# Second attention and last dense stage of a four-stage network: two parts joined, or one part

## The chip, the cores and the metric

The kernel runs on one core of a Trainium2 chip. The metric is the device time in microseconds (us) of one execution. Engines are named as in the profile: PE is TensorE's matmuls, PEld its weight loads, DVE is VectorE, ACT is ScalarE, POOL is GpSimd, SP is SyncE. Every engine runs its own list of instructions in order and waits on semaphores that the other engines raise.

## The reference

Two layers, each an attention followed by a mixture of experts, with a residual around every part and a layer norm ahead of it, over 2 x 2048 rows of 256 features. This case touches the last two parts only.

```
# second attention: time mixing with a decaying sum over the rows
k = relu(xk @ Wk.T);  r = xr @ Wr.T              # xk, xr: each row mixed with the row before it, 352 hidden
s_t = decay * s_(t-1) + k_t                      # per hidden feature, along the sequence
y = (r * s) @ Wv.T
x = x + layernorm(y) * gamma + beta

# last dense experts: 8 experts of 64 hidden features, the top 2 of each row
gate = softmax over the two largest of (xn @ router.T), zero for the other experts
h = silu(xn @ w1) * (xn @ w3) * gate             # 8 * 64 = 512 hidden features in 4 pieces of 128
x = x + h @ w2
```

## The kernel before

`x` stays in the on-chip memory: 32 tiles of 128 rows by 256 features. A block is four tiles (512 rows), so there are `NB` = 8 blocks. In the second attention a block's tiles alternate between the two sequences (`tile_of`, p * 16 + 4i); in the dense stages block b is simply tiles 4b to 4b + 3.

`macaron_kernel` calls three parts one after the other: `ffn1("ffn1a", ...)`, `attn1(...)` and `ffn1("ffn1b", ...)`. Each part opens an `nc.Block` with one body per engine. At the end of a block all engines join; then GpSimd clears the semaphores of the scopes that close there (`Scope.__exit__`, L162), and at the start of the next block it writes a mark (`Opened.pool`, L2008) for which the other engines wait.

Within a part the blocks are software-pipelined by `staged`: round w runs the body with blocks w + 2, w + 1, w, w - 1 and w - 2, those outside 0 to 7 left out. Rounds 0, 1 and the last ones are written out, those between run in a hardware loop. The order on each engine is the order of the code; there is no planner.

Attention (`attn1`), round w: norm of block w + 2, mixing of w + 1, key and receptance matmuls (`keys`, L2791 and L2796) and scan (L2667) of block w, projection (`down`, L2806) of block w - 1 with its layer norm (`y_moments` L2684, `y_norm` L2632 to L2639 on GpSimd, `y_normed` L2748 on ScalarE), and scale and add to `x` (`scale_y` L2695, `add` L2703) of block w - 2. Rounds 8 and 9 hold only the projection of block 7, its norm, and its scale and add. In the last rounds `attn1` already starts the dense stage's `DenseFirst` for block 0: norm, transposes (`pe_turn`), router scores (`pe_score`) and their copy (`act_keep_raw`, L2058), and VectorE's moments of block 1.

Dense stage (`ffn1`), round w: moments of block w + 2; norm, transposes (L279), the two copies out of PSUM (`act_turned` L2046, `act_turned16` L2052) and scores of block w + 1; of block w the turned scores (`turn_scores` L2349, `keep_logits` L2294) and the gates (top 2, `diff` L2198, `tanh` L2319, one-hot products, `split`), turned by TensorE (L2356); of block w - 1 the four pieces of up-projection (`up` L2366, with `keep_ab` L2301 and L2303 on ScalarE), the gate spread over the hidden features (`spread` L2375) and the product (`hidden` L2235, L2240); of block w - 2 the down-projection (`down` L2385) and the add to `x` (L2246), in two halves. SP stores a block once it is added (L2140). Round 0 holds no up-projection but that of piece 0 at its end.

In `ffn1a` the blocks 4 to 7 of `x` are summed by accumulating transfers on GpSimd's queue (`combine.pool_add`).

Of the kernel before, what the change touches and what calls it, by code (L numbers as in the profile page):

```python
# [15 lines left out]
P = 128  # L16
D = 256
# [100 lines left out]
def staged(eng, body, n, start=0, written_out=False):  # L118


    def peeled(rounds):
        for w in rounds:
            body(*(number(b) if 0 <= b < n else None for b in range(w + 2, w - 3, -1)))
# [1953 lines left out]
def ffn1(nc, name, x, con, ew, first, ps_a, opened, combine=None, x_out=None, load_next=None, following=None):  # L2077

    with Scope(nc, name) as sc:
        ps_t, ps_r = first.ps_t, first.ps_r
        ps_g = sc.psum("ps_g", [2 * E1, 2 * BN], BF16)
        ps_b = sc.psum("ps_b", [P, 512])
        ps_c = sc.psum("ps_c", [P, 512])
        ps_y = sc.psum("ps_y", [P, BT // 2, D])  # L2090
        ln, xb, raw_t = first.ln, first.xb, first.raw_t
        raw_made, raw_kept, xb_made, b_made, logits_made, logits_kept = (
            first.raw_made, first.raw_kept, first.xb_made, first.b_made, first.logits_made, first.logits_kept)
        w1, w3, w2, pick, ident16 = ew.w1, ew.w3, ew.w2, ew.pick, ew.ident16
        logits = sc.sb("logits", [P, 2, BT, E1])
        top = sc.sb("top", [P, BT, 8])
        top_u = sc.sb("top_u", [P, BT, 8], U32)
        top_at = sc.sb("top_at", [P, BT, 8])
        diff = sc.sb("diff", [P, BT])
        waiter = sc.sb("waiter", [P, 1])  # L2100
        part = sc.sb("part", [P, 2, BT])
        hot = sc.sb("hot", [P, 2, BT, E1])
        gate = sc.sb("gate", [P, BT, E1])
        split = sc.sb("split", [P, BT, 2 * E1], BF16)
        gate_t = sc.sb("gate_t", [2 * E1, BN], BF16)
        b16 = sc.sb("b16", [P, NM1, BN], BF16)
        silu = sc.sb("silu", [P, NM1, BN], BF16)
        prod = sc.sb("prod", [P, 2, BN], BF16)
        h = sc.sb("h", [P, 2, NM1, BN], BF16)
        names = ("g_step diff_made part_made split_made "  # L2110
                 "g_turned g_kept a_made a_kept ab_kept prod_made c_made h_made y_made y_added stored")
        (g_step, diff_made, part_made, split_made,
         g_turned, g_kept, a_made, a_kept, ab_kept, prod_made, c_made, h_made, y_made, y_added, stored) = (
             sc.sem(n) for n in names.split())
        wide = [P, BT, E1]
        G_STEPS = 10

        def tile_of(j):
            return lambda t: j[0] * BT + t

        opened.count += 1
        with nc.Block(no_gpsimd_drain=True) as block:
            @block.sync
            def _(sp):
                opened.wait(sp)
                if combine:
                    combine.sp(2)
                    combine.sp(3)
                    sp.wait_ge(ln.transposed, 1)
                    combine.sp_base(4)  # L2130
                    combine.sp_base(5)
                    for b in (6, 7):
                        sp.wait_ge(combine.sum_step[b - 2], 32)
                        combine.sp_base(b)
                    if load_next:
                        load_next()
                if x_out is not None:
                    with sp.Fori(0, NB) as b:
                        sp.wait_ge(y_added, 2 * b + 2)
                        sp.dma_start(x_out[:, ds(b * BT, BT), :], x[:, ds(b * BT, BT), :]).then_inc(stored, 16)  # L2140
                    sp.wait_ge(stored, 16 * NB)

            @block.gpsimd
            def _(pool):
                opened.pool()
                if combine:
                    ln.pool(number(1))
                    ln.pool(number(2))
                    combine.pool_add(4, 1)
                    combine.pool_add(5, 1)  # L2150
                    combine.pool_add(4, 2)
                    combine.pool_add(5, 2)
                    combine.pool_add(4, 3)
                    ln.pool(number(3))
                    combine.pool_add(5, 3)
                    combine.pool_add(6, 1)
                    combine.pool_add(7, 1)
                    ln.pool(number(4))
                    combine.pool_add(6, 2)
                    combine.pool_add(7, 2)  # L2160
                    ln.pool(number(5))
                    combine.pool_add(6, 3)
                    combine.pool_add(7, 3)
                    ln.pool(number(6))
                    ln.pool(number(7))
                else:
                    each(pool, ln.pool, NB, 2)
                if following:
                    following.pool_first()

            @block.vector
            def _(dve):
                opened.wait(dve)
                v = nc.vector

                def stepped(b, n):

                    dve.wait_ge(g_step, G_STEPS * b + n)

                def gates(j, part_no):  # L2180

                    b, p, i = j
                    if part_no == 0:
                        after(dve, g_step, G_STEPS * b)
                        dve.wait_ge(logits_kept, b + 1)
                        v.memset(waiter[:], 0.0)
                        for t in range(BT):
                            ins = v.max(top[:, t, :], logits[:, p, t, :])
                        ins.then_inc(g_step, 1)
                    elif part_no == 1:  # L2190
                        stepped(b, 1)
                        v.memset(waiter[:], 0.0)
                        for t in range(BT):
                            ins = v.max_index(top_u[:, t, :], top[:, t, :], logits[:, p, t, :])
                        ins.then_inc(g_step, 1)
                    elif part_no == 2:
                        stepped(b, 2)
                        v.tensor_tensor(diff[:], top[:, :, 1], top[:, :, 0], ALU.subtract).then_inc(diff_made, 1)  # L2198
                        v.tensor_copy(top_at[:], top_u[:]).then_inc(g_step, 1)
                    elif part_no == 3:  # L2200
                        stepped(b, 3)
                        for r in range(2):
                            ins = v.tensor_tensor(hot[:, r],
                                                  con[:, C_IOTA:C_IOTA + E1].unsqueeze(1).to_broadcast(wide),
                                                  top_at[:, :, r].unsqueeze(2).to_broadcast(wide), ALU.is_equal)
                        ins.then_inc(g_step, 1)
                    elif part_no == 4:
                        dve.wait_ge(part_made, b + 1)
                        v.tensor_scalar(part[:], part[:], 0.25, 0.25, ALU.mult, ALU.add).then_inc(g_step, 3)
                    elif part_no == 7:  # L2210
                        stepped(b, 7)
                        for r in range(2):
                            ins = v.tensor_tensor(hot[:, r], hot[:, r],
                                                  part[:, r, :].unsqueeze(2).to_broadcast(wide), ALU.mult)
                        ins.then_inc(g_step, 1)
                    elif part_no == 8:
                        stepped(b, 8)
                        v.tensor_tensor(gate[:], hot[:, 0], hot[:, 1], ALU.add).then_inc(g_step, 1)
                    elif part_no == 9:
                        stepped(b, 9)  # L2220
                        after(dve, g_turned, b)
                        v.tensor_copy(split[:, :, 0:E1], gate[:]).then_inc(g_step, 1)
                    else:
                        stepped(b, 10)
# [28 lines left out]
                def work(j2, j1, j0, je, jy):  # L2253
                    for m in range(NM1):
# [3 lines left out]
                        if je:  # L2258
                            hidden(je, m, 0)
# [674 lines left out]
```

## Time and profile before

| | us |
|---|---|
| median of 3 runs (lowest, highest) | 1056.75 (1055.28, 1057.07) |
| profiled execution, its own time | 1058.43 |
| span of the profiled execution | 1056.6 |
| last attention part, from its mark to its last add | 816.6 to 959.4 |
| last dense part, from its mark to the end | 960.5 to 1056.6 |

The page's first lines, and from its 40 slices those of the two engines, the clock and the DMA:

```profile
PE 933.2 (88%) x5414; PEld 581.2 (55%) x5432; DVE 698.0 (66%) x2510; ACT 550.1 (52%) x1066; POOL 381.8 (36%) x464
...
PE   6999699998999799989998998946986999994886
...
DVE  4688433327887578864797423177886899964885
...
PEclk9999799998999999999899999976997999996998
DMA  9868988965442362114427888769900000000112
```

A slice is 26.4 us; each digit is the busy share in tenths, for PEclk the granted clock in tenths of full speed. The lists of rows below come from the same execution; times in them count from the start of the span.

### The profile page before, as it was taken

How to read it: one execution, taken by the hardware profiler on the slowest of the kernel's cores; microseconds unless marked ns; L12 is line 12 of the kernel's file. 1: busy time of each engine (PE TensorE's matmuls, PEld its weight loads, DVE VectorE, ACT ScalarE, POOL GpSimd, SP SyncE). 2: the span in 40 equal slices, each digit the busy share in tenths (PEclk: the TensorE clock that was granted, in tenths of full speed). 3: DMA queues.
4: the chain of work that ended last, by engine and by line, in shares of the span. 5: the costliest groups of instructions: out<-in, count | busy, mean ns of one | idle time of the engine just before them, and what ended most of it. 6: DMA issues, size and time to landing. Idle time of an engine off the chain costs nothing. (4 is left out here: it accounts for less than half of the span.)

```text
span 1056.6 us, 17608 instructions
## 1 busy us (share of the span) xinstructions
PE 933.2 (88%) x5414; PEld 581.2 (55%) x5432; DVE 698.0 (66%) x2510; ACT 550.1 (52%) x1066; POOL 381.8 (36%) x464
## 2 busy tenths in 40 slices
PE   6999699998999799989998998946986999994886
PEld 4756566655566467656756666532443565652442
DVE  4688433327887578864797423177886899964885
ACT  6722133334666866659322333235885555445893
POOL 3105768740000122322007788613211465531110
PEclk9999799998999999999899999976997999996998
DMA  9868988965442362114427888769900000000112
GB/s 321 320 226 294 180 193 211 215 130 191 135 158 75 140 230 105 74 49 144 180 66 154 170 239 199 112 217 233 204 0 1 1 1 0 0 1 1 42 40 80
DMA packets 77738, 140.74 MB, mean 133 GB/s; under 512 B 16433, under 2 KB 47521, under 8 KB 75553
## 3 DMA queue, kind: packets, MB, share of 16 engines
q1 hardware_dynamic: 60576, 111.28, 30.4%
q0 software_dynamic: 17088, 28.58, 17.3%
q8 instruction: 34, 0.56, 0.2%
q14 instruction: 40, 0.32, 0.1%
HBM read 82.17 MB, written 58.72 MB: 133 GB/s over the span
## 5 line engine op out<-in xcount | busy, mean ns | idle before, releaser
L740 POOL DMA_INDIRECT ffn_sums<-ffn0a_xT,ffn0a_into x40 | 62.5, 1562 | 19.9 <-issue 9.8
L740 POOL DMA_INDIRECT ffn_sums<-ffn0b_xT,ffn0b_into x40 | 62.7, 1567 | 14.2 <-issue 10.4
L2366 PE MATMUL main_ps_k<-dense_first_xb,main_w 128*128 128x512 bf16 x112 | 36.6, 398 | 19.4 <-ACT ffn1a_silu L2301 9.6
L2791 PE MATMUL main_ps_k<-mixing_first_xk,mixing_wk 128*128 128x512 f32 (+1 forms) x96 | 47.0, 613 | 4.2 <-POOL main_opened_mark L2008 4.2
L1196 DVE TENSOR_TENSOR ffn0a_h<-ffn0a_sg,ffn0a_ps_b 128x160 f32<-128x160 f32 x32 | 10.3, 321 | 54.0 <-ACT ffn0a_sg L1031 53.9
L1196 DVE TENSOR_TENSOR ffn0b_h<-ffn0b_sg,ffn0b_ps_b 128x160 f32<-128x160 f32 x32 | 10.3, 321 | 53.1 <-ACT ffn0b_sg L1031 53.0
L2796 PE MATMUL attn_ps_r<-mixing_first_xr,mixing_wr 128*128 128x512 f32 (+1 forms) x96 | 45.3, 594 | 0.0
L2806 PE MATMUL attn_ps_y<-mixing_wv,attn_out 128*128 128x256 f32 (+1 forms) x192 | 43.0, 379 | 1.2 <-ACT attn_yn L2748 1.2
L1822 DVE COPY_PREDICATED main_spare<-attn_attend_causal,attn_attend_ps_a 128x1024 f32<-128x1024 int32 x32 | 39.8, 1297 | 5.9 <-issue 5.9
L891 PE MATMUL ffn0b_ps_b<-main_x,ffn0b_h 128*32 128x256 f32 (+2 forms) x144 | 43.5, 403 | 0.0
L891 PE MATMUL ffn0a_ps_b<-main_x,ffn0a_h 128*32 128x256 f32 (+2 forms) x144 | 43.5, 403 | 0.0
L869 PE MATMUL ffn0a_ps_b<-ffn0a_early,main_x 128*128 128x160 f32 x256 | 42.4, 310 | 0.0
L869 PE MATMUL ffn0b_ps_b<-ffn0b_early,main_x 128*128 128x160 f32 x256 | 41.3, 305 | 1.0 <-DMA main_x<-w_experts 0.6
L2806 PEld LDWEIGHTS attn_ps_y<-mixing_wv,attn_out 128*128 128x128 f32 (+1 forms) x192 | 36.4, 190 | 9.5 <-issue 3.3
L869 PEld LDWEIGHTS ffn0a_ps_b<-ffn0a_early,main_x 128*128 128x128 f32 x256 | 37.7, 195 | 5.4 <-issue 4.2
L869 PEld LDWEIGHTS ffn0b_ps_b<-ffn0b_early,main_x 128*128 128x128 f32 x256 | 36.6, 190 | 6.4 <-issue 3.8
L259 POOL TENSOR_TENSOR attn_head_ln_ve<-attn_head_ln_moments,attn_head_ln_eps 128x4 f32<-128x4 f32 x8 | 2.2, 276 | 98.2 <-DVE attn_head_ln_moments L235 98.2
L2667 DVE TENSOR_TENSOR_SCAN attn_st<-mixing_keep,mixing_first_carry,attn_kr 128x512 f32<-128x512 f32 (+1 forms) x24 | 31.5, 1313 | 9.3 <-ACT attn_kr L2741 9.2
L439 POOL DMA_INDIRECT ffn0a_early<-ffn_rows,ffn0a_token x10 | 12.6, 1256 | 61.0 <-issue 60.7
L1798 POOL TENSOR_TENSOR attn_attend_state_m<-attn_attend_state,attn_attend_heads 128x256 f32<-128x256 f32 x15 | 10.9, 727 | 65.2 <-DVE attn_attend_state L1843 65.2
L439 POOL DMA_INDIRECT ffn0b_early<-ffn_rows,ffn0b_token x10 | 11.4, 1136 | 63.9 <-DVE ffn0b_token L424 61.5
L1041 ACT ACTIVATE ffn0b_xT<-ffn0b_ps_b,ffn0b_scale 128x256 f32<-128x256 f32 x40 | 18.9, 473 | 27.5 <-PE ffn0b_ps_b L891 26.2
(500 smaller groups left out, 2619.0 us busy)
## 6 DMA issues: line engine op xcount, KB each, us to landing
main_x<-w_experts SPq DMA_DIRECT2D x16, 1536.0 KB, 6.9
main_spare<-ffn_sums SPq DMA_DIRECT2D x20, 1024.0 KB, 5.5
ffn_sums<-main_lent SPq DMA_DIRECT2D x36, 512.0 KB, 6.0
ffn_sums<-main_x SPq DMA_DIRECT2D x28, 512.0 KB, 3.7
main_x<-ffn_sums POOLq DMA_DIRECT2D x12, 512.0 KB, 7.1
ffn_rows<-ffn0a_early SPq DMA_DIRECT2D x8, 512.0 KB, 9.3
main_spare<-ffn_sums SPq DMA_DIRECT2D x8, 512.0 KB, 4.6
ffn_rows<-ffn0b_early SPq DMA_DIRECT2D x8, 512.0 KB, 3.1
```

What stands on the lines that cost most here:

```text
L439: self.nc.gpsimd.indirect_dma_start(out=rows[:, a, :], out_offset=None, in_=table[:, :], in_offset=IndirectOffsetOnAxis(ap=self.token[:, g ...
L740: g.indirect_dma_start(out=sums[:, :], out_offset=IndirectOffsetOnAxis(ap=into[:, at, j:j + 1], axis=0), in_=ys[:, n % NY, :], in_offset=N ...
L869: ins = mm(ps_b[:, p, j * CAP:(j + 1) * CAP], we[:, r, n, j, k * F:(k + 1) * F], xgT[:, k, e // ME % 2, e % ME].rearrange("p a b -> p (a b)"),
L891: ins = mm(ps_b[row:row + m, 2 + piece % 2, 0:D], eh[:, p, at:at + m], we[:, r, n, 2, :], start=True, stop=True)
L1041: s.activation(ys[:, n % NY, :], ps_b[:, 2 + n % 2, 0:D], ACT.Copy, scale=scale[:, g, j:j + 1]).then_inc(piece_kept, 1)
L1196: v.tensor_tensor(eh[:, p, :], esg[:, p, :], ps_b[:, p, CAP:2 * CAP], ALU.mult).then_inc(eh_made, 1)
L1822: vec.copy_predicated(att[:, p, s].rearrange("p (r n) i -> p r n i", n=2), causal[:].unsqueeze(1).unsqueeze(1).to_broadcast([P, 4, 2, P]), ...
L2366: ins = mm(ps[:], wt[:, k, m * P:(m + 1) * P], xb[:, p, k, :], start=k == 0, stop=k == KD - 1)
L2667: v.tensor_tensor_scan(st[0:rows, m % 2], keep[0:rows, m:m + 1].to_broadcast([rows, BN]), kr[0:rows, m % 2], carry[0:rows, p, m:m + 1], AL ...
L2791: ins = mm(ps_k[0:rows, m % 2], wk[:, k, at:at + rows], xk[:, p, k, :], start=k == 0, stop=k == KD - 1)
L2796: ins = mm(ps_r[0:rows, m % 2], wr[:, k, at:at + rows], xr[:, p, k, :], start=k == 0, stop=k == KD - 1)
L2806: ins = mm(ps_y[:, t, :], out[0:rows, p, m, t * P:(t + 1) * P], wv[0:rows, m, :], start=m == 0, stop=m == NMH - 1)
```

## The change

The body of `ffn1` becomes a function `dense_stage` that returns one function per engine, with the same instructions. `ffn1` (now for `ffn1a` alone) opens a block around them. `attn1` takes the functions of the last dense stage into its own block: there is one block, without a join, clears or a mark between. Each engine's list runs the attention's rounds to round 7 and then a hand-written order, in which the rest of the attention (rounds 8 and 9) and the dense stage's round 0 (on VectorE also round 1) are interleaved. Four PSUM banks (`ps_four`) are held for the whole of both parts. New waits: `spread(0, 0)` for the last `yn` (its PSUM bank was the projection's), VectorE's moments for the attention's add to their block, and VectorE ahead of the loop for all adds. The scopes of the attention, of the mixing and of the dense stage now close at the end of the kernel. The lines of the first dense stage's transfers are carried over as they are.

```diff
+def one_round(body, n, w):
+    body(*(number(b) if 0 <= b < n else None for b in range(w + 2, w - 3, -1)))
+
+def staged(eng, body, n, start=0, stop=None, written_out=False):
...
-    peeled(range(n - 2, n + 2))
+    peeled(range(n - 2, n + 2 if stop is None else stop))
...
+def dense_stage(nc, sc, x, con, ew, first, ps_a, ps_four, combine=None, x_out=None, load_next=None, following=None,
+                tail=None):
+    ps_g = ps_four[0:2 * E1, 0].bitcast(BF16)
+    ps_b, ps_c, ps_y = ps_four[:, 1], ps_four[:, 2], ps_four[:, 3].rearrange("p (t d) -> p t d", d=D)
...
+        def moments(j):
+            if tail and isinstance(j[0], int):
+                dve.wait_ge(tail.x_added, tail.added_with(j[0]))
...
+        def spread(j, m):
+            c = NM1 * j[0] + m
+            if tail and isinstance(c, int) and c == 0:
+                pe.wait_ge(tail.yn_made, NB)
...
+    return sync, gpsimd, vector, scalar, tensor
...
+class Tail:
+    def added_with(self, b):
+        return 2 * (b % (NB // 2)) + b // (NB // 2) + 1
...
-        ps_r = sc.psum("ps_r", [P, 2, 512])
-        ps_y = sc.psum("ps_y", [P, BT, D])
+        ps_r = ps_four[:, 0:2]
+        ps_y = ps_four[:, 2:4].rearrange("p n (t d) -> p (n t) d", d=D)
...
                 staged(pool, work, NB)
+                dense_gpsimd(pool)
...
-                staged(dve, work, NB)
+                staged(dve, work, NB, stop=NB)
+                begin, gates, dense_moments, dense_work = dense_vector(dve)
+                scale_y(number(NB - 2))
+                for n in (0, 1, 2):
+                    gates(number(0), n)
+                add(number(NB - 2))
+                y_moments(number(NB - 1))
+                for n in (3, 4, 7, 8, 9, 10):
+                    gates(number(0), n)
+                dense_moments(number(2))
+                one_round(dense_work, NB, 1)
+                scale_y(number(NB - 1))
+                add(number(NB - 1))
+                dve.wait_ge(x_added, NB)
+                staged(dve, dense_work, NB, start=2)
...
-                staged(act, work, NB)
+                staged(act, work, NB, stop=NB)
+                begin, keep_logits, tanh, dense_work = dense_scalar(act)
+                keep_logits(number(0))
+                dense.act_apply(number(1), 0)
+                dense.act_apply(number(1), 1)
+                tanh(number(0))
+                dense.act_turned(number(1))
+                dense.act_turned16(number(1))
+                dense.act_keep_raw(number(1))
+                y_normed(number(NB - 1))
+                staged(act, dense_work, NB, start=1)
...
-                staged(pe, work, NB)
+                staged(pe, work, NB, stop=NB)
+                begin, turn_scores, gates, up, dense_work = dense_tensor(pe)
+                pe.wait_ge(dense.raw_kept, 1)
+                turn_scores(number(0))
+                down(number(NB - 1))
+                up(number(0), 0)
+                dense.pe_turn(number(1))
+                dense.pe_score(number(1))
+                gates(number(0))
+                staged(pe, dense_work, NB, start=1)
```

## Rows read from the trace of the kernel before

**Rows 1.** Windows: stretch, length, busy of PE, PEld, DVE, ACT, POOL; clock; DMA.
```profile
951.00:960.50 9.50, 0.19 (x1) 0.00 (x0) 4.25 (x11) 1.93 (x4) 1.55 (x5) 0.64 0.00 0
960.50:969.00 8.50, 3.90 (x29) 2.96 (x31) 4.29 (x33) 4.89 (x11) 1.61 (x5) 0.50 0.01 2
969.00:979.00 10.00, 8.06 (x49) 3.49 (x50) 6.29 (x33) 8.32 (x18) 0.00 (x0) 0.91 0.00 0
...
989.00:999.00 10.00, 8.80 (x67) 4.66 (x65) 8.94 (x44) 9.07 (x20) 1.64 (x4) 1.00 0.17 55
```

**Rows 2.** Timeline, end of the attention: start, length, engine, line, operation [idle before].
```profile
945.49 0.28 ACT L2058 ACTIVATE dense_first_raw_t<-main_ps_k 128x128 f32<-128x128 f32 x1
945.76 5.43 PE L2806 MATMUL attn_ps_y<-mixing_wv,attn_out 128*128 128x256 f32 x24 [1.20 <-ACT attn_yn L2748]
...
954.60 0.20 POOL L2639 TENSOR_TENSOR attn_y_shift<-attn_y_mean,attn_rstd 128x4 f32<-128x4 f32 x1
954.84 1.93 ACT L2748 ACTIVATE attn_yn<-attn_ps_y,attn_y_shift,attn_rstd 128x256 f32<-128x256 f32 x4 [7.76 <-POOL attn_y_shift L2639]
956.80 1.23 DVE L2695 TENSOR_TENSOR attn_yg<-attn_yn,mixing_gamma 128x1024 f32<-128x1024 f32 x1 [3.73 <-ACT attn_yn L2748]
958.13 1.23 DVE L2703 TENSOR_TENSOR main_x<-main_x,attn_yg 128x1024 f32<-128x1024 f32 x1
...
960.61 0.47 PE L2349 MATMUL main_ps_k<-main_con,dense_first_raw_t 128*128 128x128 f32 x1 [9.43 <-POOL main_opened_mark L2008]
```

**Rows 3.** Timeline, prologue of the last dense stage.
```profile
966.18 1.02 ACT L2046 ACTIVATE dense_ln_xT<-main_ps_t 128x1024 f32<-128x1024 f32 x1 [2.08 <-PE main_ps_t L279]
967.10 1.02 ACT L2052 ACTIVATE dense_first_xb<-main_ps_t 128x1024 bf16<-128x1024 f32 x1
...
970.90 0.59 ACT L2301 ACTIVATE ffn1b_silu<-main_ps_k 128x512 bf16<-128x512 f32 x1
```

**Rows 4.** Timeline, rounds 1 and 2, at the full clock.
```profile
975.19 1.07 PE L279 MATMUL main_ps_t<-main_con,dense_ln_xn 128*128 128x128 f32 x8 [0.26 <-issue]
...
979.09 0.59 PE L2366 MATMUL ffn1b_ps_b<-dense_first_xb,main_w 128*128 128x512 bf16 x2
979.22 0.57 ACT L2311 ACTIVATE ffn1b_gate_t<-ffn1b_ps_g 16x512 bf16<-16x512 bf16 x1
979.52 0.27 PE L2349 MATMUL main_ps_k<-main_con,dense_first_raw_t 128*128 128x128 f32 x1
979.99 0.60 ACT L2301 ACTIVATE ffn1b_silu<-main_ps_k 128x512 bf16<-128x512 f32 x1
```

**Rows 5.** Timeline, rounds 2 to 4.
```profile
981.48 0.20 POOL L319 TENSOR_TENSOR dense_ln_shift<-dense_ln_neg_mean,dense_ln_rstd 128x4 f32<-128x4 f32 x1
982.24 0.16 DVE L2198 TENSOR_TENSOR ffn1b_diff<-ffn1b_top 128x4 f32<-128x4 f32 x1
983.76 0.20 ACT L2319 ACTIVATE ffn1b_part<-ffn1b_diff 128x4 f32<-128x4 f32 x1
...
991.52 0.20 POOL L319 TENSOR_TENSOR dense_ln_shift<-dense_ln_neg_mean,dense_ln_rstd 128x4 f32<-128x4 f32 x1
991.86 1.09 ACT L2037 ACTIVATE dense_ln_xn<-main_x,dense_ln_shift,dense_ln_rstd 128x256 f32 x2
...
1001.89 1.09 ACT L2037 ACTIVATE dense_ln_xn<-main_x,dense_ln_shift,dense_ln_rstd 128x256 f32 x2
```

**Rows 6.** Timeline, GpSimd beside VectorE in the attention's loop.
```profile
850.48 1.27 DVE L2667 TENSOR_TENSOR_SCAN attn_st<-mixing_keep,mixing_first_carry,attn_kr 128x512 f32<-128x512 f32 x1
850.57 1.18 POOL L2528 TENSOR_TENSOR mixing_first_neg_mean<-mixing_ln_moments,mixing_first_minus 128x4 f32<-128x4 f32 x1
```

**Rows 7.** Windows, dense TensorE work at the lower clock in another stage.
```profile
514.00:520.00 6.00, 6.00 (x14) 3.42 (x14) 2.37 (x7) 3.14 (x4) 0.00 (x0) 0.50 0.72 254
```

**Rows 8.** Chain that ended last: semaphore clears on GpSimd's queue at the join.
```profile
959.67 0.11 POOLq L162
...
960.32 0.07 POOLq L162
```

More of the change, by code:

```diff
@@ L2074, in pe_score @@
         ins.then_inc(self.raw_made, 1)
-def ffn1(nc, name, x, con, ew, first, ps_a, opened, combine=None, x_out=None, load_next=None, following=None):
-    with Scope(nc, name) as sc:
[L2086 to L2119, printed above, removed]
@@ L2125, in _ @@
                 opened.wait(sp)
[L2126 to L2141, printed above, removed]
+                sync(sp)
             @block.gpsimd
@@ L2145, in _ @@
                 opened.pool()
[L2146 to L2169, printed above, removed]
+                gpsimd(pool)
             @block.vector
@@ L2173, in _ @@
                 opened.wait(dve)
[L2174 to L2224, printed above, removed]
-                        v.tensor_tensor(split[:, :, E1:2 * E1], gate[:], split[:, :, 0:E1], ALU.subtract)\
-                            .then_inc(split_made, 1)
@@ L2242, in add @@
-                def add(j, half):
-                    b, p, i = j
-                    dve.wait_ge(y_made, 2 * b + half + 1)
-                    rows = x[:, ds(b * BT + half * (BT // 2), BT // 2), :]
-                    v.tensor_tensor(rows, ps_y[:], rows, ALU.add).then_inc(y_added, 1)
-                def moments(j):
-                    if combine and j[0] in combine.summed:
-                        dve.wait_ge(combine.sum_step[j[0]], 16 * (NTAB - 1))
-                    ln.dve_moments(j, tile_of(j))
@@ L2280, in _ @@
-                if combine:
-                    combine.dve(number(1), 0)
-                    combine.dve(number(1), 1)
-                    moments(number(1))
-                staged(dve, work, NB, written_out=combine is not None)
+                begin, gates, moments, work = vector(dve)
+                begin()
+                staged(dve, work, NB, written_out=True)
             @block.scalar
@@ L2335, in _ @@
-                if combine:
-                    first.act_turned(number(0))
-                    first.act_turned16(number(0))
-                    ew.cast_constants()
-                    first.act_keep_raw(number(0))
+                begin, keep_logits, tanh, work = scalar(act)
+                begin()
                 staged(act, work, NB)
@@ L2370, in spread @@
-                def spread(j, m):
-                    c = NM1 * j[0] + m
-                    pe.wait_ge(g_kept, j[0] + 1)
-                    after(pe, h_made, c)
-                    mm(ps_c[:], pick[0:2 * E1, m, :], gate_t[:], start=True, stop=True).then_inc(c_made, 1)
-                def down(j, half):
-                    b, p, i = j
-                    pe.wait_ge(h_made, NM1 * (b + 1))
-                    if half or isinstance(b, int):
-                        after(pe, y_added, 2 * b + half)
-                    for t in range(BT // 2):
-                        for m in range(NM1):
-                            ins = mm(ps_y[:, t, :], h[:, p, m, (half * (BT // 2) + t) * P:][:, 0:P], w2[:, m, :],
-                                     start=m == 0, stop=m == NM1 - 1)
-                    ins.then_inc(y_made, 1)
@@ L2420, in _ @@
-                if combine:
-                    first.pe_turn(number(0))
-                    first.pe_score(number(0))
-                    pe.wait_ge(ew.constants_cast, 1)
+                begin, turn_scores, gates, up, work = tensor(pe)
+                begin()
                 staged(pe, work, NB)
-                if following:
-                    following.ln.pe(number(1))
+                following.ln.pe(number(1))
 HID = 352
@@ L2613, in attn1, with _ @@
         NMH = len(MH)
+        tail = Tail(x_added, yn_made, out_made)
+        sync, dense_gpsimd, dense_vector, dense_scalar, dense_tensor = dense_stage(
+            nc, more, x, con, ew, dense, ps_k[:, 1], ps_four, x_out=x_out, tail=tail)
         opened.count += 1
         with nc.Block(no_gpsimd_drain=True) as block:
+            @block.sync
+            def _(sp):
+                opened.wait(sp)
+                sync(sp)
             @block.gpsimd
```

440 lines of the change are left out of this document (303 added, 137 removed).

## The prediction

> **What bounds the kernel now.** I began with the page's 40 slices. In the 37th, which begins at 951 us, TensorE's busy share and granted clock both fall, with no transfers there. So I asked for the stretches around that point. Between two dense stretches lie 18 us with TensorE almost idle: 0.19 us busy of 9.5, then 3.90 of 8.5 at a granted clock of 0.50, the lower of its two levels [rows 1]. No transfer is under way there. The timeline shows why. The attention's last projection ends at 945.76 + 5.43 = 951.19. Behind it comes a chain with one engine at a time: moments on VectorE, GpSimd's norm until 954.80, ScalarE's `yn` until 956.77, VectorE's scale and add until 958.13 + 1.23 = 959.36. Then come the join and the semaphore clears, and TensorE starts the dense stage at 960.61 after 9.43 us of waiting for the mark [rows 2]. What follows is the dense stage's prologue, again a serial chain. Its end I take at the first silu of block 0, 970.90 [rows 3]. From there the rounds repeat every 1001.89 − 991.86 = 10.03 us [rows 5], with all three engines about 90% busy [rows 1], so a gain must come from ahead of 970.90.
>
> **Part 1: the handover.** The dense prologue needs nothing of the last attention block, so the change lays it under that block's tail. I follow the new order, with durations at the full clock.
> - The scores of block 0 are kept at 945.49 + 0.28 = 945.77 [rows 2], as before.
> - TensorE: `turn_scores` 0.27 [rows 4], then the projection `down(7)` 5.43, then `up(0,0)`: two pairs of matmuls, a pair every 979.52 − 979.09 = 0.43 [rows 4], so 0.86; then the transposes of block 1, 1.07 [rows 4].
> - ScalarE: `act_turned` and `act_turned16`, 967.10 − 966.18 + 1.02 = 1.94 [rows 3]; `keep_raw` 0.28; the moved `y_normed(7)` 1.93 [rows 2]; then `gate_t` and the logits, 979.99 − 979.22 = 0.77 until the silu [rows 4].
>
> Sum: 0.27 + 5.43 + 0.86 + 1.07 + 1.94 + 0.28 + 1.93 + 0.77 = 12.55, so the silu starts at 945.77 + 12.55 = 958.3 instead of 970.90: **12.6 us earlier**.
>
> Beside that chain, at no cost while the cover holds: GpSimd's shift for `y_normed(7)`, which before came 954.80 − 951.19 = 3.61 after the projection [rows 2]. The projection now ends at 945.77 + 0.27 + 5.43 = 951.47, so the shift is there at 955.1, and ScalarE wants it at 955.6. VectorE did 4.25 + 4.29 us between 951 and 969 [rows 1], of which the scale and add (2.46) move behind round 1. The other 6.08 would end at 951.47 + 6.08 = 957.6 even if none of the gate arithmetic ran under the projection; `gate_t` wants it then. Uncovered, either costs the chain one for one. The added wait of `spread(0, 0)` for `yn_made` has only TensorE's round 1 behind it and is met at 957.6, ahead of the silu. The new wait of VectorE for `x_added` follows its own add. SP's output loop is unchanged and first wanted in round 2.
>
> **Part 2: TensorE's clock.** Before, TensorE stopped at 951.19, and the mean of 0.64 over 951 to 960.5 puts the fall near 953.7. A mean of 0.91 over 969 to 979 puts the rise near 970.8, when round 1 began [rows 1]. So round 1 then ran at the full level. Now TensorE has from 953.4 to 958.3 only short bursts (scores, gate transposes, one turn), and I expect the fall there too, with the rise some us into round 1. From the silu (970.90) to the transposes (975.19 [rows 4]) were 4.3 us, with ten matmuls of 512 columns in them at 0.215: 2.15 us, 4.3 at the lower level. With 0.7 for the silu and its wake-up the transposes start 0.7 late, and part of their 1.07 at the lower level makes it **1.1 us lost**. Bounds: 0 without a fall, and 3.0, half of the six dense microseconds that one earlier stretch ran at 0.50 [rows 7].
>
> **Part 3: the scale and add behind round 1.** They put 959.36 − 956.80 = 2.56 us [rows 2] into VectorE's queue ahead of `gates(2)`. In round 2 the logit difference of block 2 ended at 982.24 + 0.16 = 982.40 and ScalarE took it at 983.76 [rows 5]: 1.36 of slack, so ScalarE, and TensorE behind it, come 1.2 late. VectorE idles about 1.1 of 10 us per round [rows 1] and is then still 1.5 late with the next moments. GpSimd's next shift ended at 991.72 and ScalarE used it at 991.86 [rows 5], 0.14 of slack, so 1.4 late. I take **1.4 us lost**; bounds 0 and 2.56.
>
> In that place a GpSimd instruction runs beside VectorE's scale. A 0.2 us GpSimd operation took 1.18 us beside a VectorE scan over two SBUF operands [rows 6], ending with it. The shift of block 3 (981.48 [rows 5]) would so end with the scale, near 981.0 + 1.23 = 982.3, 0.6 after 981.68. That is less than the 1.2 already counted at ScalarE's next step, so it adds nothing. If the add went ahead of it too, it would end near 983.6, and 1.9 instead of 1.2 would be lost: 0.7 more. The Trainium skill ("SBUF — State Buffer", section "SBUF: two separate sides") speaks for such holds: VectorE and GpSimd share a port pair under an exclusive lock, and the loser blocks for a whole instruction; the trace agrees, with 1.18 for 0.2, and by that rule alone the sum stays as it is, since one instruction's hold is covered.
>
> **Part 4: the join.** It goes with part 1. Its semaphore clears (four, from 959.67 to 960.32 + 0.07 [rows 8]) don't go: those scopes now close behind the last store, where nothing covers them: **0.7 us lost**; bounds 0 and 1.2, the whole stretch from 959.36 to TensorE's start at 960.61 [rows 2].
>
> The accumulating transfers that the title names are already there before, on GpSimd's queue in the first dense stage; the diff carries their lines over unchanged: 0. Banks and tiles change names and addresses, not instructions: 0.
>
> **Sum.** 12.6 − 1.1 − 1.4 − 0.7 = 9.4 us. The profiled execution's own time is 1058.43 (span 1056.6), 1.68 above the median of the three runs. It gives 1049.0 for a profiled run and 1056.75 − 9.4 = **1047.4 us** for the median.
>
> **Rivals.**
> 1. The prices stay covered: the clock doesn't fall and VectorE catches up. Then 12.6 − 0.7 = 11.9, 1044.9 us. For it: the bursts are dense up to 953.4. Against: 983.76 − 982.40 is not enough slack. Chance 0.14.
> 2. Every price at its upper bound: 12.6 − 3.0 − 2.56 − 1.2 = 5.8, less the 0.7 of a longer GpSimd hold: 5.1, 1051.6 us. For it: ScalarE, VectorE and TensorE are all near 90%, so a delay is hardly regained. Chance 0.20.
> 3. Slower: the clock falls and stays at the lower level through whole rounds. A round holds 8.80 us of TensorE work [rows 1], 17.6 at that level, 7.6 more than now. Without my own clock term the gain is 10.5, eaten after 1.4 rounds; three such rounds give 1056.75 − 10.5 + 22.8 = 1069.1 us. Against: in the rounds TensorE pauses about a microsecond at a time and the clock is 1.00 [rows 1]; even the longest dense stretch at 0.50 lasted little over 6 us [rows 7]. The Trainium skill ("TensorE: Matmul & The Clock Gate", "HAM oscillation — how this bites in real kernels") warns of bursts that each start cold after a wait; the rounds of this trace don't show it. Chance 0.03.
> 4. It doesn't overlap: some wait in the new order still holds round 1 behind the last add. Then only the join (1.2) goes and the clears (0.7) come back: 1056.2 us. For it: four hand-written orders must mesh. Against: I found no such wait. Chance 0.05.
>
> **The numbers.** Forecast 0.58, in 1045.5 to 1049.5. A measurement here can tell 0.2%, some 2 us, from no change. Faster: the forecast with rivals 1 and 2, 0.92; same: rival 4, 0.05; slower: rival 3, 0.03. The range of 1044.0 to 1051.5 goes from rival 1, with a microsecond of scatter, to rival 2.
>
> **What would show it.** After: silu of block 0 near 958.3 (part 1); granted clock below 1 between about 956 and 964, and full in round 2 (part 2); ScalarE's `part` of round 2 waiting about a microsecond for VectorE, and GpSimd's shift of block 3 ending with the scale (part 3); four clears more at the end (part 4); rounds of 10.0 us from round 3. A round-1 silu later than 961, a round 2 over 12.5 us, or any later round over 10.5 us would make the prediction wrong.

## The result and the profile after

The changed kernel took 1050.96 us (median of 5 runs, 1050.45 to 1051.34) beside 1057.07 us for the kernel before (5 runs, 1055.28 to 1060.67): a ratio of 0.9933, 95% interval 0.9911 to 0.9956. That is faster by more than the 0.2% that can be told: 6.1 us gained where 9.4 were expected. The time lies inside the whole range of 1044.0 to 1051.5, but outside the 1045.5 to 1049.5 that the forecast itself was given; it is 3.6 us above the forecast of 1047.4 and only 0.6 below rival 2 (1051.6). Timed twice more, as e8 and e11 below, the same kernel gained 7.3 and 10.1 us. The profiled execution took 1051.34 us, its span 1049.5 us (before: 1058.43 and 1056.6).

The two executions had reached ScalarE's last table load at 945.69 us (after) and 945.79 us (before), so I count every later stage from that load. The first view is the timeline of the handover after; it answers to [rows 2 to 4] (start, length, engine, line, operation, and in brackets the idle time before it and its releaser).

```profile
945.69 1.28 ACT L2846 ACT_TABLE_LOAD   x1
945.73 0.33 PE L2341 MATMUL main_ps_k<-main_con,dense_first_raw_t 128*128 128x128 f32 x1 [1.27 <-ACT dense_first_raw_t L2063]
945.89 5.37 PE L2886 MATMUL main_ps_four<-mixing_wv,attn_out 128*128 128x256 f32 x24
...
951.96 1.04 PE L284 MATMUL main_ps_t<-main_con,dense_ln_xn 128*128 128x128 f32 x8
953.03 1.02 ACT L2051 ACTIVATE dense_ln_xT<-main_ps_t 128x1024 f32<-128x1024 f32 x1 [3.70 <-PE main_ps_t L284]
953.96 1.02 ACT L2057 ACTIVATE dense_first_xb<-main_ps_t 128x1024 bf16<-128x1024 f32 x1
...
954.68 0.20 POOL L2694 TENSOR_TENSOR attn_y_shift<-attn_y_mean,attn_rstd 128x4 f32<-128x4 f32 x1
954.86 0.28 ACT L2063 ACTIVATE dense_first_raw_t<-main_ps_k 128x128 f32<-128x128 f32 x1
955.01 1.95 ACT L2818 ACTIVATE attn_yn<-main_ps_four,attn_y_shift,attn_rstd 128x256 f32<-128x256 f32 x4
...
956.81 0.57 ACT L2301 ACTIVATE ffn1b_gate_t<-main_ps_four 16x512 bf16<-16x512 bf16 x1
...
957.36 0.57 ACT L2291 ACTIVATE ffn1b_silu<-main_ps_k 128x512 bf16<-128x512 f32 x1
```

The last projection (L2886) is now followed by dense work without a join, and the first silu starts at 957.36 instead of 970.90 [rows 3]. What came of it is in the windows after, which answer to [rows 1] (stretch, length, busy of PE, PEld, DVE, ACT, POOL, granted clock, DMA).

```profile
951.00:957.00 6.00, 3.12 (x34) 2.03 (x32) 4.64 (x26) 3.96 (x8) 2.11 (x7) 0.99 0.00 0
957.00:963.70 6.70, 5.62 (x15) 2.00 (x16) 3.56 (x23) 5.71 (x14) 0.95 (x2) 0.50 0.00 1
963.70:974.00 10.30, 7.46 (x52) 3.25 (x51) 8.95 (x40) 7.36 (x16) 2.13 (x4) 1.00 0.01 2
974.00:980.80 6.80, 6.38 (x25) 3.46 (x30) 4.90 (x18) 4.71 (x8) 0.00 (x0) 0.50 0.00 1
980.80:982.70 1.90, 1.90 (x26) 1.14 (x26) 1.86 (x9) 0.86 (x2) 1.17 (x3) 1.00 0.00 0
989.50:999.50 10.00, 8.80 (x63) 4.43 (x64) 9.03 (x43) 8.89 (x20) 1.59 (x4) 1.00 0.16 54
```

Ahead of round 3 the granted clock is at its lower level (0.50, 1.2 GHz) twice: for 6.8 us in round 1, which was forecast, and for another 6.8 us in round 2, which was not. Rounds 3 to 6 are as before. Round 2 in the timeline of after, from `turn_scores` of one round to that of the next:

```profile
967.54 0.28 PE L2341 MATMUL main_ps_k<-main_con,dense_first_raw_t 128*128 128x128 f32 x1
...
968.97 1.22 DVE L2751 TENSOR_TENSOR attn_yg<-attn_yn,mixing_gamma 128x1024 f32<-128x1024 f32 x1
...
969.50 0.74 POOL L324 TENSOR_TENSOR dense_ln_shift<-dense_ln_neg_mean,dense_ln_rstd 128x4 f32<-128x4 f32 x1
...
970.29 1.22 DVE L2759 TENSOR_TENSOR main_x<-main_x,attn_yg 128x1024 f32<-128x1024 f32 x1
970.38 1.09 ACT L2042 ACTIVATE dense_ln_xn<-main_x,dense_ln_shift,dense_ln_rstd 128x256 f32 x2 [1.28 <-POOL dense_ln_shift L324]
...
973.44 0.20 ACT L2331 ACTIVATE ffn1b_part<-ffn1b_diff 128x4 f32<-128x4 f32 x1 [1.01 <-DVE ffn1b_top_at L2188]
...
974.78 1.97 PE L284 MATMUL main_ps_t<-main_con,dense_ln_xn 128*128 128x128 f32 x8
...
982.73 0.27 PE L2341 MATMUL main_ps_k<-main_con,dense_first_raw_t 128*128 128x128 f32 x1
```

It takes 982.73 − 967.54 = 15.19 us; before it took 10.73. ScalarE's `part` (L2331) waits 1.01 us for VectorE, and the transposes (L284) take 1.97 us at the lower level instead of 1.07 at the full one [rows 4].

At the end of the span the semaphore clears on GpSimd's queue (count, shortest/median/longest in ns, first and last start), first after, then before:

```profile
L167 POOLq EVENT_SEMAPHORE_RANGE_CLEAR  x10: 45/90/286, 1048.2 to 1049.4; - x10
```

```profile
L162 POOLq EVENT_SEMAPHORE_RANGE_CLEAR  x6: 45/92/286, 1055.8 to 1056.5; - x6
```

The stages, all read from the timelines (us):

| stage | before | after | gained | forecast |
|---|---|---|---|---|
| table load to first silu | 25.11 | 11.67 | 13.44 | 12.6 |
| first silu to round 2 | 8.62 | 10.18 | −1.56 | −1.1 |
| round 2 | 10.73 | 15.19 | −4.46 | −1.4 |
| rounds 3 to 6 | 40.07 | 40.07 | 0.00 | 0 |
| from there to the last add | 21.87 | 21.70 | 0.17 | 0 |
| last add to the end | 4.41 | 5.00 | −0.59 | −0.7 |
| sum | 110.81 | 103.81 | 7.00 | 9.4 |

Where most of the missing gain went is the third line. The 0.17 of the fifth isn't the change's. From the start of round 7 to the last add takes 21.02 or 21.03 us in the nine profiles whose clock falls only after the last add, and 21.70 to 22.52 in the five where it falls ahead of it, before and after among them. So lengths that run to the end differ by up to 1.5 us between executions with the same rounds. The widest pair are two more profiles of the changed kernel, e8 (first) and e12, from round 7 to the last add, columns as above:

```profile
1020.71:1043.23 22.52, 17.64 (x89) 7.89 (x88) 14.09 (x46) 9.44 (x20) 0.00 (x0) 0.89 0.21 71
```

```profile
1018.02:1039.05 21.03, 16.15 (x89) 7.30 (x88) 14.09 (x46) 9.44 (x20) 0.00 (x0) 1.00 0.22 76
```

### The profile page after: what moved, and what is told of

The parts are those of the page before. It is cut to its first block and busy times, and to the rows that moved or that the text cites. A ratio compares the mean times of both kernels' runs of the same rounds, so it can differ in the third digit from the quotient of the medians.

```text
span 1049.5 us, 17589 instructions
## 1 busy us (share of the span) xinstructions
PE 934.9 (89%) x5412; PEld 581.0 (55%) x5432; DVE 698.6 (67%) x2510; ACT 549.8 (52%) x1066; POOL 381.6 (36%) x463
## 5 line engine op out<-in xcount | busy, mean ns | idle before, releaser
L2876 PE MATMUL main_ps_four<-mixing_first_xr,mixing_wr 128*128 128x512 f32 (+1 forms) x96 | 45.2, 593 | 0.0
L2886 PE MATMUL main_ps_four<-mixing_wv,attn_out 128*128 128x256 f32 (+1 forms) x192 | 42.9, 379 | 0.0
L2886 PEld LDWEIGHTS main_ps_four<-mixing_wv,attn_out 128*128 128x128 f32 (+1 forms) x192 | 36.4, 190 | 8.1 <-issue 3.3
L2358 PE MATMUL main_ps_four<-dense_first_xb,main_w 128*128 128x512 bf16 x126 | 40.1, 400 | 0.1
```

Of the source, the lines that this page charges most:

```text
L2358: ins = mm(ps[:], wt[:, k, m * P:(m + 1) * P], xb[:, p, k, :], start=k == 0, stop=k == KD - 1)
L2876: ins = mm(ps_r[0:rows, m % 2], wr[:, k, at:at + rows], xr[:, p, k, :], start=k == 0, stop=k == KD - 1)
L2886: ins = mm(ps_y[:, t, :], out[0:rows, p, m, t * P:(t + 1) * P], wv[0:rows, m, :], start=m == 0, stop=m == NMH - 1)
```

## The experiments

All start from the changed kernel. Stage lengths are those of one profiled execution of each, counted from the last table load; "lower" is how long the granted clock was at 0.50 in rounds 1 and 2, read from half-microsecond windows. The ratio is to the kernel before, timed on the same chip.

| run | ratio, 95% interval | round 1 | lower | round 2 | lower | load to end |
|---|---|---|---|---|---|---|
| the changed kernel | 0.9933 (0.9911–0.9956) | 12.34 | 6.8 | 15.19 | 6.8 | 103.81 |
| e1_no_scale_add | 0.9883 (0.9855–0.9910) | 13.77 | 10.2 | 10.73 | 0 | 100.08 |
| e2_busy_round1 | 0.9856 (0.9830–0.9883) | 10.73 | 0 | 12.39 | 0 | 98.74 |
| e3_busy_round2 | 0.9922 (0.9891–0.9953) | 13.74 | 10.2 | 12.41 | 0 | 101.81 |
| e5_between | 0.9903 (0.9874–0.9933) | 12.36 | 6.8 | 10.73 | 0 | 98.68 |
| e6_between_busy | 0.9906 (0.9875–0.9936) | 11.27 | 0 | 10.73 | 0 | 97.57 |
| e7_one_after_other | 0.9995 (0.9966–1.0024) | – | – | 10.73 | 0 | 109.38 |
| e8_after_again | 0.9925 (0.9897–0.9953) | 11.35 | 3.4 | 12.39 | 0 | 100.85 |
| e9_scale_between_busy | 0.9900 (0.9858–0.9941) | 10.74 | 0 | 11.27 | 0 | 98.40 |
| e10_add_on_gpsimd | 0.9899 (0.9857–0.9940) | 11.99 | 0 | 10.75 | 0 | 98.26 |
| e11_after_look | 0.9905 (0.9873–0.9937) | 13.76 | 10.2 | 12.39 | 0 | 101.73 |
| e12_after_look | not timed | 11.36 | 3.4 | 12.39 | 0 | 99.35 |
| e13_after_look | not timed | 11.35 | 3.4 | 12.40 | 0 | 100.88 |

Rounds are counted from `turn_scores` to `turn_scores`. The ratios scatter more between chips than most of these stages differ, so the verdicts rest on the stages; the last column holds the 1.5 us of the clock at the end as well. The first silu is 11.67 to 11.68 us after the table load in every row but e7, whose round 1 is left out because its clock had fallen long before.

**Without the scale and add.** The last block's scale and add are left out, so that block of x lacks its attention term.

```diff
-                scale_y(number(NB - 1))
-                add(number(NB - 1))
-                dve.wait_ge(x_added, NB)
+                dve.wait_ge(x_added, NB - 1)
```

> Leaves out the scale and the add of the attention's last block (2.56 us of VectorE behind round 1; block 7 of x goes on without them). A round is counted from one turn of the scores to the next; round 2 takes 15.2 us in the changed kernel and took 10.7 before the change. Theory A (the scale and add cause the whole loss of round 2: they hold GpSimd's shift and VectorE's gates, the gaps that follow let TensorE's clock fall a second time): round 2 near 10.8, no fall in it, about 4.4 us less in all, 1046.6. Rival B (the second fall comes from round 1 having run at the lower level, or from where the clock's changes happen to lie): round 2 stays over 13, and 1.9 us less at most, 1049.

Round 2 is 10.73, as before the change, where every profile of the changed kernel has 12.39 or more: that loss hangs on these two instructions. Whether the second fall of the clock hangs on them too, one execution can't tell (see the changed kernel again, below). Round 1 is 13.77 with the lower level for 10.2 us; it is not the scale and add that bring the clock down there.

**TensorE kept busy in round 1.** Eleven matmuls on data at hand, into a bank that is free then, behind the `turn_scores` of round 1.

```diff
...
             if j0:
                 pe.wait_ge(raw_kept, j0[0] + 1)
                 turn_scores(j0)
+            if tail and je and j0 and isinstance(je[0], int) and je[0] == 0:
+                keep_busy(11, 1)
```

> Adds eleven matmuls of 512 columns (0.215 us each at the full level) to TensorE in the 2.5 us for which it waits ahead of round 1, into PSUM that nobody uses at that time. Scale and add stay. Theory A: the first fall goes, round 1 comes 1.5 us earlier, round 2 still holds the GpSimd hold and VectorE's lag and stays at 13 to 15: 1049.5. Rival B: without the first fall there is no second one, round 2 below 12: 1046.5.

Windows of e2, round 1 and round 2, columns as above:

```profile
958.00:969.00 11.00, 9.56 (x62) 4.21 (x60) 7.98 (x42) 10.75 (x26) 1.60 (x5) 1.00 0.01 2
969.00:981.40 12.40, 9.06 (x65) 4.64 (x66) 11.55 (x51) 9.62 (x20) 2.28 (x5) 1.00 0.00 1
```

The clock stays full, and round 1 is 10.73. The fall is missing in all four kernels that have these matmuls (e2, e6, e9, e10) and is there in all eight profiles without them (e7 apart). So it is TensorE's pause around the first silu (955.53 to 958.08 in the changed kernel, with short bursts ahead of it) that lets the clock fall, and filling the pause is enough to keep it. Round 2 is 12.39 at the full clock, between the two expectations (13 to 15, and below 12): the scale and add cost 1.66 us there by themselves. The timeline of e2 in round 2 has the same two waits as after:

```profile
971.94 1.09 ACT L2042 ACTIVATE dense_ln_xn<-main_x,dense_ln_shift,dense_ln_rstd 128x256 f32 x2 [1.28 <-POOL dense_ln_shift L324]
...
975.00 0.20 ACT L2331 ACTIVATE ffn1b_part<-ffn1b_diff 128x4 f32<-128x4 f32 x1 [1.01 <-DVE ffn1b_top_at L2188]
...
976.34 1.09 PE L284 MATMUL main_ps_t<-main_con,dense_ln_xn 128*128 128x128 f32 x8 [0.22 <-ACT dense_ln_xn L2042]
```

**TensorE kept busy in round 2.** Four such matmuls at each of two places of round 2; TensorE's rounds are written out instead of looped.

```diff
...
+            second = tail and je and isinstance(je[0], int) and je[0] == 1
...
+                if second:
+                    keep_busy(4, 2)
...
-                staged(pe, dense_work, NB, start=1)
+                staged(pe, dense_work, NB, start=1, written_out=True)
```

> Adds twice four such matmuls in round 2, where TensorE waits 0.9 us for ScalarE's silu and 1.1 us for VectorE's product (TensorE's rounds are written out for that, in the same order). Theory A splits the 4.5 us of round 2 into 1.9 of late engines, which stay, and 2.5 of the lower clock, which go: round 2 near 12.6, 1048.5. If the lower clock in round 2 costs nothing by itself, round 2 stays at 15 and the time at 1051.

Round 2 is 12.41 with no fall, the same as in e2 without these matmuls, so filling TensorE's waits there gives back nothing of the 1.66. That they prevented the second fall isn't shown: without them it came in only one of five profiles.

**The scale and add between round 1's own work.** The scale behind the first gate step of round 1 on VectorE, the add behind the second.

```diff
...
-                one_round(dense_work, NB, 1)
-                scale_y(number(NB - 1))
-                add(number(NB - 1))
+                dense_work(*(number(b) if 0 <= b < NB else None for b in (3, 2, 1, 0, -1)),
+                           between={0: lambda: scale_y(number(NB - 1)), 1: lambda: add(number(NB - 1))})
```

> The same instructions as the changed kernel, but VectorE's scale goes into round 1 ahead of the first product with the spread gate, and the add ahead of the second, where VectorE waits 1.4 and 1.1 us for TensorE. Theory A: nothing is left behind round 1, round 2 back to about 10.8 without a fall, 4 us less: 1047. Rival C (VectorE is 90% busy, its 2.5 us must be paid wherever they stand): round 1 longer by what round 2 gains, 1050 to 1051.

Timeline of e5 in round 2, the same instructions as shown for e2:

```profile
975.24 0.20 POOL L324 TENSOR_TENSOR dense_ln_shift<-dense_ln_neg_mean,dense_ln_rstd 128x4 f32<-128x4 f32 x1
975.58 1.09 ACT L2042 ACTIVATE dense_ln_xn<-main_x,dense_ln_shift,dense_ln_rstd 128x256 f32 x2 [0.74 <-POOL dense_ln_shift L324]
...
977.53 0.20 ACT L2333 ACTIVATE ffn1b_part<-ffn1b_diff 128x4 f32<-128x4 f32 x1
...
978.85 1.09 PE L284 MATMUL main_ps_t<-main_con,dense_ln_xn 128*128 128x128 f32 x8 [0.24 <-ACT dense_ln_xn L2042]
```

The shift takes 0.20 again, ScalarE waits 0.74 instead of 1.28 for it and not at all at `part`, and round 2 is 10.73. Round 1, with the same lower stretch as in the changed kernel, stays at 12.36: there the two instructions lie where TensorE is slow and VectorE has room. That VectorE must pay for them wherever they stand is refuted for that round.

**Both cures, and half of one.** e6 joins e2 and e5; e9 is e6 with the add left behind round 1.

> Both cures together: VectorE's scale and add of the last attention block inside round 1 (as in e5_between), and TensorE kept busy in round 1 by eleven matmuls on data at hand (as in e2_busy_round1). Stage lengths are taken from the last table load of ScalarE. Theory (two separate prices: the clock's fall in round 1, and VectorE's queue in round 2): no fall, so round 1 10.7 us, and nothing behind round 1, so round 2 10.7 us; last add at about 92.0 and end at about 97.1 us after the table load, 6.7 less than the changed kernel's 103.8 and 1.6 less than either cure alone; median about 1044 us. Rival (the two prices hide one another: TensorE has slack where VectorE is late): one of the cures is then worth nothing beside the other, and the end stays at 98.7. Rival (VectorE has to pay for 2.4 us somewhere, and in e5_between the slow clock only hid that): round 1 comes to 12 us or more at full clock.

> TensorE kept busy in round 1 as in e2_busy_round1, the scale inside round 1 and only the add (1.22 us) left behind it. At full clock the two together cost round 2 1.66 us (12.39 for 10.73). Theory (VectorE's queue: 2.44 us come in, 0.8 of them fit into slack): 1.22 - 0.8 = 0.4 lost, round 2 11.1 to 11.2 us. Rival (the hold of GpSimd's shift by whichever VectorE instruction runs beside it, with ScalarE's xn behind it): the add holds the shift as the scale did, ScalarE's xn waits the same 1.3 us, and round 2 stays at 12.0 to 12.4 us. Rival (all of it is slack until VectorE is later than ScalarE's 1.4 us): round 2 10.7 us.

e6 ends 97.57 us after the load, the earliest of all, but 0.5 later than expected: without the slow clock the add costs round 1 its 0.54 (11.27 for 10.73). In e9 the scale in round 1 is free (10.74) and the add behind it costs 0.54 as well; rounds 1 and 2 together are 22.00 us in e6 and 22.01 in e9, and their ends differ only by the last stretch. The size expected for e9's round 2 (11.1 to 11.2) came from VectorE's queue; it came out near that (11.27) for the reason of the first rival, as its timeline shows:

```profile
968.88 1.22 DVE L2768 TENSOR_TENSOR main_x<-main_x,attn_yg 128x1024 f32<-128x1024 f32 x1
969.41 0.74 POOL L324 TENSOR_TENSOR dense_ln_shift<-dense_ln_neg_mean,dense_ln_rstd 128x4 f32<-128x4 f32 x1
970.29 1.09 ACT L2042 ACTIVATE dense_ln_xn<-main_x,dense_ln_shift,dense_ln_rstd 128x256 f32 x2 [1.29 <-POOL dense_ln_shift L324]
...
972.24 0.20 ACT L2333 ACTIVATE ffn1b_part<-ffn1b_diff 128x4 f32<-128x4 f32 x1
```

`part` has no wait: one instruction of 1.22 us fits into VectorE's slack. What is late is the shift, held beside the add (0.74 − 0.20 = 0.54), and ScalarE behind it. With two instructions (e2) VectorE is later still: `part` stands 5.90 us behind `turn_scores` in e2, 4.79 in e9, 4.25 in e5. So the hold alone makes `part` 0.54 late, and the queue takes it to 1.65.

In the same set of runs e6 took 1048.69 us and the changed kernel (e8) 1051.80. The intervals of their ratios overlap, so that e6 beats the changed kernel rests on the stages: from the load to round 7, which leaves out the last stretch, 71.59 beside 73.35 to 77.11 in the five profiles of it. Over the kernel before, its ratio (0.9906) is clear by itself.

**No join, but one after the other.** Each engine finishes its attention instructions before its first dense one.

```diff
...
-                staged(pe, work, NB, stop=NB)
+                staged(pe, work, NB)
                 begin, turn_scores, gates, up, dense_work = dense_tensor(pe)
-                pe.wait_ge(dense.raw_kept, 1)
-                turn_scores(number(0))
-                down(number(NB - 1))
...
-                staged(pe, dense_work, NB, start=1)
+                staged(pe, dense_work, NB)
```

> One part without a join, but each engine finishes all its attention instructions before its first dense one, so nothing of the dense prologue lies under the last block's tail. Theory (the gain is the overlap of the prologue, hardly the join): VectorE's gates start behind the last add, about 2.1 us earlier than with the join, so the first silu comes 23.0 us after the table load (25.1 before the change, 11.7 with it), and the end about 109.3 after it, 1.5 less than before the change (2.1 less 0.6 for the clears at the end). Rival (the join itself, with its drain, mark and clears, was what cost): the first silu comes below 15 us. Rival (engines that are free run ahead by themselves, so the written-out order adds little): the first silu comes between 15 and 20.

Its timeline between the last add and the first silu:

```profile
956.85 1.23 DVE L2759 TENSOR_TENSOR main_x<-main_x,attn_yg 128x1024 f32<-128x1024 f32 x1
958.12 0.17 DVE L2177 MAX8 ffn1b_top<-ffn1b_logits 128x8 f32<-128x8 f32 x1
...
960.78 1.94 PE L284 MATMUL main_ps_t<-main_con,dense_ln_xn 128*128 128x128 f32 x8 [10.76 <-issue]
...
967.49 0.59 ACT L2291 ACTIVATE ffn1b_silu<-main_ps_k 128x512 bf16<-128x512 f32 x1
```

The silu starts 22.97 us after the load and the end is at 109.38, where 23.0 and 109.3 were expected, and the time (0.9995) can't be told from before. The missing join is worth 25.11 − 22.97 = 2.1 us, less 0.6 at the end; the other 22.97 − 11.67 = 11.3 are the order in which the instructions are written.

**The add on GpSimd.** e9 with the last add as a GpSimd instruction behind the shift of block 2, and VectorE's rounds written out.

```diff
...
+            ln.pool(number(2))
+            tail.pool_add()
...
+                    g.tensor_tensor(tiles, tiles, yg[:], ALU.add).then_inc(x_added, 1)
```

> TensorE kept busy in round 1, the scale on VectorE inside round 1 as in e9_scale_between_busy, and the last add given to GpSimd behind its shift of block 2; VectorE's rounds from the second on are written out instead of looped. Theory (the 0.54 us that the add costs in round 1 of e6_between_busy, 11.27, or in round 2 of e9_scale_between_busy, 11.27, is VectorE's queue alone): rounds 1 and 2 both 10.73, last add about 92.1 and end about 97.0 us after the last table load. A GpSimd add of this size (the attention's beta) took 2.35 us beside VectorE's moments at their usual 1.40, so VectorE isn't expected to slow. Rival (GpSimd's long add holds up VectorE's operations on SBUF, or comes so late that the shift of block 3 is late): round 1 or round 2 at 11.3 us or more and the end at 97.6 or later.

Timeline of e10 in round 1:

```profile
965.55 2.37 POOL L2729 TENSOR_TENSOR main_x<-main_x,attn_yg 128x1024 f32<-128x1024 f32 x1 [2.56 <-issue]
...
965.93 2.26 DVE L2229 TENSOR_TENSOR ffn1b_prod<-ffn1b_silu,ffn1b_b 128x512 bf16<-128x512 bf16 x1
```

The rival came in. VectorE's product, 0.41 us elsewhere in that round, takes 2.26 and ends just behind GpSimd's add (965.55 + 2.37 = 967.92, the product 968.19). Round 1 is 11.99, worse than with the add on VectorE.

**The changed kernel again.** Four more executions, unchanged, for the second fall.

> The changed kernel once more, for the second fall of the clock, in round 2, which its profile showed (round 1 12.3, round 2 15.2 us). Theory A (the second fall follows from the gap that VectorE's scale and add leave in TensorE's work): it comes again and round 2 is about 15. Theory B (it hangs on where in the stage the first rise lies, which differs from one execution to the next): if round 1 is again 12.3 us (the lower level for 6.8 us), round 2 is about 15 again; if round 1 is 13.7 (10.2 us at the lower level), round 2 is 12.4 without a second fall. Theory C (it was a single event): round 2 is 12.4 whatever round 1 is.

> The changed kernel once more, beside e10_add_on_gpsimd, and a third profile of its clock. So far round 1 followed the time that TensorE spent at the lower level there: none 10.7, 3.4 us 11.35, 6.8 us 12.3, 10.2 us 13.7; and round 2 was 12.39 without a second fall (e8_after_again) and 15.19 with one. Theory (the second fall needs the lower level to end in the second half of round 1): with 3.4 us or less no second fall and round 2 12.4; with 6.8 us round 2 15 again. Rival (a single event): round 2 12.4 with any length.

> As e11_after_look, a fourth profile of the changed kernel: round 1 at 10.7 to 13.8 by the length of the lower level; the theory has round 2 at 15 only where that length is 6.8 us, the rival at 12.4 always.

> A fifth profile of the changed kernel, for the second fall alone. In the four so far the lower level in round 1 lasted 6.8 us (round 2 with a second fall, 15.2), 3.4, 10.2 and 3.4 us (no second fall, 12.39 each). Theory (the second fall needs the 6.8 us): 15.2 if that length comes again. Rival (a single event): 12.4 with any length; another length than 6.8 us tells nothing between them.

Windows of e8: the lower stretch in round 1, the rest of round 1, round 2. The fence after it has the lower stretch and round 2 of e11.

```profile
959.80:963.10 3.30, 3.30 (x8) 0.86 (x9) 1.92 (x12) 3.19 (x9) 0.00 (x0) 0.50 0.00 0
963.30:968.00 4.70, 4.55 (x40) 2.44 (x39) 3.87 (x15) 4.05 (x9) 0.00 (x0) 1.00 0.00 0
968.20:980.60 12.40, 9.24 (x65) 4.62 (x66) 11.56 (x52) 9.54 (x20) 2.36 (x5) 1.00 0.01 2
```

```profile
961.40:971.50 10.10, 8.33 (x22) 3.31 (x23) 4.70 (x29) 7.85 (x18) 1.28 (x3) 0.50 0.00 1
...
973.80:986.20 12.40, 9.23 (x65) 4.53 (x65) 11.55 (x52) 9.21 (x19) 2.35 (x5) 1.00 0.00 1
```

The first fall came in all five executions, with 3.4 us at the lower level three times, 6.8 and 10.2 once each; round 1 follows it (11.35, 12.34, 13.76). The second fall came once in five. The other four have round 2 at 12.39 or 12.40, and gain 9.1 to 11.5 us over the profile before where the first gained 7.0. Up to round 7 that is 8.8 to 11.2 beside 7.4; the rest is the clock at the end.

## Why the prediction was right, and where it missed

- **Part 1, the handover: right in kind, 0.9 us better.** From `keep_raw`'s end to the silu the chain took 957.36 − 945.67 = 11.69 us for 12.55 forecast. `keep_raw` (0.28) was not on the chain: ScalarE ran it between `turned16` and a `yn` that starts as `turned16` ends. And neighbours on one engine overlap: `down` starts 0.16 behind the start of `turn_scores`, `gate_t` 0.15 before the end of `yn`. GpSimd's shift was there at 954.88 (955.1 forecast) and nobody waited for it.
- **Part 2, the clock: right in place, 0.5 short in size.** It fell at 956.9 and rose at 963.7 (956 and 964 forecast); it cost 1.56 us for 1.1. Against e2's 8.57 us from silu to round 2 it cost 0.6 to 3.0 in the five executions, up to the upper of the stated bounds (0 and 3.0). That bound came from six dense microseconds at the lower level; e11 was there for 10.2, 8.33 busy of 10.10. The Trainium skill ("TensorE: Matmul & The Clock Gate", "HAM oscillation — how this bites in real kernels") warns of bursts that start cold after a wait. Round 1 of this trace agrees, with 0.50 over 6.7 us.
- **Part 3, the scale and add: the mechanism right, one size a little short, and the statement on the clock wrong.** At the full clock they cost 1.66 us for 1.4. The slack at `part` was 1.36 as read from [rows 5] (e5: from 976.17, the end of the logit difference, to 977.53). But VectorE came 2.89 us late, not 2.56: the logit difference starts 5.62 us behind `turn_scores` in e2 and 2.73 in e5, as VectorE stands idle for 0.35 behind the add before its next instruction. 2.89 − 1.36, and 0.12 for the handover to ScalarE, is 1.65. The hold of GpSimd's shift until the scale's end was there (970.24 beside 970.19) and hidden behind the queue, as forecast; e9 shows it bare, at 0.54. The step that failed is "full in round 2". The clock fell there a second time and cost 15.19 − 12.39 = 2.80 us more, so that round 2 passed the 12.5 us named as the mark of a wrong prediction. No term of the sum stood for it. Over the five profiles that step missed once.
- **Part 4, the clears: 0.59 for 0.7.** Ten clears instead of six behind the last store.
- **The rivals.** That the prices stay covered is refuted by the second and third line of the stages, that nothing overlaps by the silu. That the clock stays low through whole rounds didn't come: the two stretches cost 1.56 + 2.80 = 4.4 us. With all its prices at the upper bound, rival 2 had round 2 cost 2.56 + 0.7; it cost 4.46, and only the better handover and a smaller first fall kept the time below that rival's. So the time stayed in the range in part by luck: the room up to 1051.5 stood there for every named price at its upper bound, and a second fall that the prediction had ruled out filled it.
- **What stays open.** Why the clock fell a second time in one execution. It stood beside a first lower stretch of 6.8 us and TensorE's waits of about a microsecond in round 2. e5 had that stretch without those waits, e8 and e11 had those waits with another stretch, and neither had a second fall; the pair didn't come again, so the pair can't be told from a single event as its cause. The other four runs of the first timing, 1050.45 us and up, left no trace: whether they too had it isn't known.

## What to carry to other kernels

Dropping a join between two stages is worth the join alone, some 2 us here; the gain comes from writing the next stage's prologue into the last stage's tail, engine by engine, where e7 and the changed kernel differ by 11.3 us. When work moves behind a round, count its port as well as its time: what the other engine of the pair runs then, and what waits for that. And a moved start brings TensorE's pause with it: look at the granted clock of the round behind it in several executions, since one profile shows one outcome of several.

## What the runs showed of the hardware

- The price of one and the same pause of TensorE differs from execution to execution: 3.4, 6.8 or 10.2 us at the lower level, 0.6, 1.6 or 3.0 us of time. Eleven matmuls into an idle bank (2.54 us of TensorE's time) took it away in all four kernels that had them (e2, e6, e9, e10, one profile each).
- The hold between VectorE and GpSimd goes both ways. VectorE's 1.22 us instruction on two SBUF operands stretched a GpSimd one of 0.20 to 0.74; GpSimd's add of 2.37 us stretched a VectorE product of 0.41 to 2.26. A product with an operand in PSUM started 0.22 us ahead of that add and kept its 0.68. The Trainium skill ("SBUF — State Buffer", "SBUF: two separate sides") says that of the two engines the one that starts first keeps the shared ports for its whole instruction; both holds agree.
